# Attention: the left keys of two head groups share one transposed block, and GpSimd adds to the residual four steps behind

### Which function is being tuned?

```python
sm = jnp.einsum('nlhd,nshd->nlhs', q, k) / math.sqrt(D)
sm = jnp.where(causal_mask[None, :, None, :], -jnp.inf, sm)   # first layer only
sm = jax.nn.softmax(sm, axis=-1)
attn = jnp.einsum('nlhs,nshd->nlhd', sm, v)
x = x + attn.reshape(N, L, H * D) @ Wo.T + bo
```

### What was edited?

The third block held 52 keys of one group. It now holds the 52 left keys of group 2q at rows 0 to 51 and those of group 2q+1 at rows 64 to 115, so there are two third blocks for a batch and not four: 10 transposes and not 12, and a third copy of 256 columns and not 512. `prob` keeps the first 256 keys of each group together and the left ones behind them, so the exponential is taken in two instructions, of 208 and of 1024 columns. The rows of the values in the third block are loaded twice (7 transfers a chunk and not 6), with a mask that gives each group its half. GpSimd's addition to the residual lies four steps behind and not three.

```diff
 GS = GH * S
-SPAN = 4 * GS + NK * 128 - GS
+WHOLE = GS // 128 * 128
+LEFT = GS - WHOLE
+SPAN = 4 * WHOLE + 2 * 128
...
-for _k in range(NK):
+for _k, _at in ((0, 0), (1, 0), (2, 0), (2, 64)):
     for _h in range(GH):
         _a, _b = max(128 * _k, S * _h), min(128 * (_k + 1), S * (_h + 1))
         if _a < _b:
-            KEY_ROWS.append((_k, _a - 128 * _k, _b - 128 * _k, _a - S * _h))
+            KEY_ROWS.append((_k, _at + _a - 128 * _k, _at + _b - 128 * _k, _a - S * _h))
...
-            pool.memset(prob[:, :, 4 * GS:SPAN], 0.0).then_inc(padded, 1)
+            pool.memset(prob[:, :, 4 * WHOLE:SPAN], 0.0).then_inc(padded, 1)
...
-            skewed(pool, NIT, NB, (0, masked), (0, biases), ("turn", lambda it: query_lows(it, 0)), (-3, add))
+            skewed(pool, NIT, NB, (0, masked), (0, biases), ("turn", lambda it: query_lows(it, 0)), (-4, add))
...
-                act.activation(prob[:, n % 2, 0:4 * GS], shifted[:, n % 2].rearrange("p h s -> p (h s)"), ACT.Exp, scale=ATT_SCALE).then_inc(a.sem, 1)
+                groups = shifted[:, n % 2].rearrange("p (g j) s -> p g (j s)", g=4)
+                act.activation(left_keys(n)[:, :, 0:LEFT], groups[:, :, WHOLE:GS], ACT.Exp, scale=ATT_SCALE).then_inc(a.sem, 1)
+                act.activation(whole_keys(n), groups[:, :, 0:WHOLE], ACT.Exp, scale=ATT_SCALE).then_inc(a.sem, 1)
...
-                        act.activation(pT[:, k], bank(4 + (NK * n + k) % 2), ACT.Copy).then_inc(af.sem, 1)
+                        cols = 4 * T if k < 2 else 2 * T
+                        act.activation(pT[:, k, 0:cols], bank(4 + (NK * n + k) % 2)[:, 0:cols], ACT.Copy).then_inc(af.sem, 1)
...
-                for grp in range(4):
+                for grp in range(4 if k < 2 else 2):
+                    at = grp * WHOLE + 128 * k if k < 2 else 4 * WHOLE + grp * 128
                     last = pe.transpose(bank(4 + (NK * n + k) % 2)[:, grp * T:(grp + 1) * T],
-                                        prob[:, n % 2, grp * GS + 128 * k:grp * GS + 128 * k + 128], mem.mat("ident"))
+                                        prob[:, n % 2, at:at + 128], mem.mat("ident"))
...
-                        last = pe.matmul(bank(6 + n % 2)[rows, at:at + T], lhs[:, k, rows], pT[:, k, grp * T:(grp + 1) * T],
+                        q = grp if k < 2 else grp // 2
+                        last = pe.matmul(bank(6 + n % 2)[rows, at:at + T], lhs[:, k, rows], pT[:, k, q * T:(q + 1) * T],
...
+    key_of[:, 2] = np.where(np.arange(128) % 64 < LEFT, 256 + np.arange(128) % 64, GH * S)
     v_mask = (key_of[:, :, None] // S == head_of[None, None, :]).astype(np.float32)
+    v_mask[:, 2] *= np.arange(128)[:, None] // 64 == np.arange(128)[None, :] // 32 % 2
```

More of the change, by code:

```diff
@@ L916, in attention_block @@
     d = steps("dve_scores", " ".join(f"max{n} sub{n}" for n in range(NB)))
-    a = steps("act_exp", " ".join(f"exp{n}" for n in range(NB)))
+    a = steps("act_exp", " ".join(f"left{n} exp{n}" for n in range(NB)))
     ef = steps("pe_out", " ".join(f"T{n}0 T{n}1 T{n}2 O{n}" for n in range(NB)))
@@ L931, in by_group, with whole_keys, left_keys @@
         return v.rearrange("p (g j) s -> p g j s", g=4)
+    def whole_keys(n):
+        return prob[:, n % 2, 0:4 * WHOLE].rearrange("p (g s) -> p g s", g=4)
+    def left_keys(n):
+        return prob[:, n % 2, 4 * WHOLE:SPAN].rearrange("p (g s) -> p g s", g=4)
     def n_of(steps, it, name, n, more=""):
```

### What did one profiled run look like?

How to read it: one execution, slowest core, us unless ns; L and a number is a source line. 1 busy time by engine, 2 the same in 40 slices (tenths; PEclk the granted TensorE clock), 3 DMA queues, 4 the chain that set the end, 5 groups by cost and what they waited for, 6 DMA issues and landing times. The chain is left out here.

```text
span 1182.2 us, 24230 instructions
## 1 busy us (share of the span) xinstructions
PE 879.7 (74%) x7408; PEld 612.1 (52%) x7408; DVE 843.6 (71%) x1681; ACT 737.6 (62%) x1276; POOL 399.5 (34%) x464
## 2 busy tenths in 40 slices
PE   2884997789999776999991097976799996593008
PEld 1443676566666575788880043444467674231008
DVE  4898774466666574899992678877677776667884
ACT  2994544667777514888880068834588886277773
POOL 0000001356565247778887000000377773000000
PEclk9997898989999957999996578689899999697558
DMA  9910000111100004655531400000110100000002
GB/s 321 385 56 1 0 0 29 43 45 28 40 21 23 19 31 127 185 167 163 173 108 49 149 1 1 0 1 16 34 45 24 43 23 2 1 0 0 0 0 71
DMA packets 60304, 71.68 MB, mean 61 GB/s; under 512 B 6081, under 2 KB 39297, under 8 KB 60098
## 3 DMA queue, kind: packets, MB, share of 16 engines
q1 hardware_dynamic: 55088, 59.99, 16.7%
q0 software_dynamic: 4992, 10.36, 2.5%
q10 hardware_dynamic: 146, 0.36, 0.1%
HBM read 30.58 MB, written 30.02 MB: 51 GB/s over the span
## 5 line engine op out<-in xcount | busy, mean ns | idle before, releaser
L1038 DVE TENSOR_REDUCE attention<-psum 128x16 f32<-128x1232 f32 x64 | 92.3, 1442 | 106.0 <-PE psum L1177 106.0
L1116 ACT ACTIVATE attention<-psum 128x512 f32<-128x512 f32 x192 | 111.0, 595 | 37.5 <-PE psum L1184 36.9
L1444 POOL DMA_INDIRECT sorted_y<-experts x92 | 109.8, 1193 | 30.2 <-issue 21.6
L1184 PE MATMUL psum<-pack,attention 128*128 128x128 f32 x768 | 113.9, 285 | 7.1 <-ACT attention L1097 1.6
L1200 PE MATMUL psum<-attention 128*32 128x128 f32 x3072 | 112.7, 280 | 6.4 <-ACT attention L1116 0.2
L964 POOL MEMSET attention<- 128x1024 f32 x2 | 1.9, 954 | 331.8 <-POOLq L481 184.6
L1097 ACT ACTIVATE attention<-attention 128x1232 f32<-128x1232 f32 x64 | 78.8, 1232 | 37.8 <-DVE attention L1041 37.7
L1184 PEld LDWEIGHTS psum<-pack,attention 128*128 128x128 f32 x768 | 83.9, 143 | 30.9 <-issue 16.4
L1200 PEld LDWEIGHTS psum<-attention 128*32 128x32 f32 x3072 | 74.7, 110 | 38.1 <-ACT attention L1116 23.9
L1041 DVE TENSOR_TENSOR attention<-psum,attention 128x1232 f32<-128x1232 f32 x64 | 92.3, 1442 | 2.9
L1427 POOL DMA_INDIRECT sorted_h<-experts x64 | 68.0, 1062 | 39.3 <-DVE experts L1515 20.1
(11 more groups left out here) (340 smaller groups left out, 2331.5 us busy)
## 6 DMA issues: line engine op xcount, KB each, us to landing
sorted_h<-time_mix SPq DMA_DIRECT2D x65, 264.0 KB, 3.9
experts<-sorted_h SPq DMA_DIRECT2D x23, 264.0 KB, 3.0
experts<-in_w_moe SPq DMA_DIRECT2D x23, 260.0 KB, 2.8
experts<-in_w_moe SPq DMA_DIRECT2D x23, 256.0 KB, 3.1
attention<-attention SPq DMA_DIRECT2D x16, 154.0 KB
attention<-kv SPq DMA_DIRECT2D x16, 154.0 KB
pack<-in_pack SPq DMA_DIRECT2D x1, 2364.5 KB, 12.7
x_norm<-sorted_y SPq DMA_DIRECT2D x4, 512.0 KB, 5.4
```

Source lines behind the costliest of these rows:

```text
L1038: dve.tensor_reduce(by_group(mx[:, n % 2].unsqueeze(2))[:, :, :, 0], scores, AX.X, ALU.max).then_inc(d.sem, 1)
L1116: act.activation(pT[:, k], bank(4 + (NK * n + k) % 2), ACT.Copy).then_inc(af.sem, 1)
L1184: last = pe.transpose(bank(4 + (NK * n + k) % 2)[:, grp * T:(grp + 1) * T], prob[:, n % 2, grp * GS + 128 * k:grp * GS + 128 * k + 128], m ...
L1444: pool.indirect_dma_start(sorted_y, bass.IndirectOffsetOnAxis(dest[:, n, j:j + 1], 0), y_rows[:, n % YB, j, :], None).then_inc(stored[p], 16)
```

### How fast was the old version?

| | |
|---|---|
| median of 3 runs | 1176.37 us (1175.53 to 1179.09) |
| profiled execution | 1184.0 us, span 1182.2 us |
| PE busy | 879.7 us (74%) |
| VectorE (DVE) busy | 843.6 us (71%) |
| ScalarE (ACT) busy | 737.6 us (62%) |
| GpSimd (POOL) busy | 399.5 us (34%) |

### Faster or slower?

Run time went down by 1.2%.

The changed kernel takes 1165.32 us (1163.81 to 1167.17), the kernel before 1177.73 us beside it. The ratio is 0.9881 with a 95% interval of 0.9852 to 0.9910: faster by 14.0 us ((1 - 0.9881) x 1177.73), with an interval of 10.6 to 17.4 us. The quotient of the two medians alone is 0.9895 (12.4 us), which lies inside it. The prediction had 7.4 us (1176.4 to 1169).

The account below looks back on a forecast made before the run. It took PE with ScalarE's copies to bound the first layer, and the exponential's chain alternating with PE's the second. 1176.4 - 6.5 - 1.5 = 1168.4, taken as 1169 us, range 1164 to 1174.

Parts of the forecast that it names:

- The direction: Whole kernel: faster than before, chance 0.82; within 0.3% 0.13, slower 0.05.
- first term: First layer, ScalarE's third copy of transposed probabilities: halving it to 256 elements gains 0.2 us a batch, 6.5 us.
- two saved transposes: PE in the first layer: two transposes of 0.14 us leave PE, with no separate gain in the sum.
- PE hardly waits for those, so 0 to 1 us: GpSimd's later addition brings keys earlier, but PE hardly waits for keys: 0 to 1 us, left out of the sum.
- the two paths: Second layer: the exponential's chain and PE's alternate over two batches, leaving about 0.04 us a batch, 1.5 us.
- The pair of exponentials: Second layer, exponential to transposes: the split makes this chain 0.13 to 0.2 us longer.
- PE's part: Second layer, PE's chain from transposes to the next scores: 0.21 us shorter.

### Why was the prediction too small?

**The direction and the first term held.** The prediction said that in the first layer the weighing waits for the third copy of transposed probabilities, and that halving it gains 0.2 us a batch, 6.5 us. With the copy back at 512 columns and all else changed, that layer's batch took 4.93 us and not 4.72 us, 0.21 us, and its loop 154.0 us and not 147.7 us, 6.3 us. The prediction also gave the two saved transposes no gain of their own. That was nearly right: with 12 transposes again the ratio to the kernel before was 0.9877, the changed kernel's 0.9881, though the two layers' loops were 1.7 and 1.5 us longer. (Its products are slightly off, 32 x 0.2 is 6.4 us and 32 x 0.04 is 1.3 us, which changes nothing here.)

**The step that failed: "PE hardly waits for those, so 0 to 1 us".** This was the term for GpSimd's later addition, and the sum left it out. The addition moved alone, in the kernel before, made it faster by 5.5 us (1176.04 beside 1181.32 us, ratio 0.9953, 0.9936 to 0.9970). The addition alone put back in the changed kernel left a gain of 6.6 us out of 14.0 (ratio 0.9944 against 0.9881). In GpSimd's order of work the two key masks (0.70 us each) stood behind an addition that waited for the projected rows. In one batch of the kernel before that wait ended at 305.25, the masks ended at 307.04 and the scores started at 307.28. The trace hid it: the idle time before the scores' weight loads is named "issue 0.30", and between 240 and 412 us the groups of the kernel before book only 1.0 of the weight loads' 10.1 us of idle time there, and 0.2 us of the matmuls', to GpSimd:

```profile
L1173 PE MATMUL psum<-attention 128*128 128x308 bf16 x123 | 21.7, 299 | 1.2 <-POOL scores_split L990 0.2 <-issue 0.2
...
L1173 PEld LDWEIGHTS psum<-attention 128*128 128x128 bf16 x121 | 9.5, 97 | 10.1 <-issue 7.0 <-POOL scores_split L990 1.0
```

The sign was in the times: 0.24 us from the end of the last mask to the scores that read it. With the addition moved alone, the scores' weight loads started 0.20 us after the last load of the weighing and not 0.31 us.

**The terms don't add where two chains are level.** The prediction summed the copy and the addition. In the middle turns of the first layer (16 of its 32 batches, which run as a loop) a batch took 5.08 us before, 4.96 us with the addition moved alone, 5.08 us with the rest of the change alone, and 4.72 us with both: 0.12 + 0.00 against 0.36 us. With the old addition, the time from the transposes to the next scores was 3.84 us with either width of the third copy. **This is the main cause of the measured 14 us:** the change shortened both chains that end at the next scores, ScalarE's third copy by 0.2 us and GpSimd's keys by the wait for the projected rows, and PE's loop went from 5.08 to 4.72 us. For the whole time the surplus over the sum of the parts (14.0 against 5.5 + 6.6 = 12.1 us) lies inside the intervals; it is shown by the periods alone. In the last turn GpSimd's chain was shorter, and there the copy gained its share without the addition (5.02 to 4.81 us a batch).

Taken one after another, the parts shorten the first layer's loop like this: 158.5 us before, 156.4 us with the addition moved, 154.0 us with all of the change but the narrower copy, 147.7 us with the copy too. The addition gives 2.1 us, the copy 6.3 us. The 2.4 us between them were no term of the prediction; the two saved transposes are the likely part (with 12 transposes in the changed kernel the loop was 1.7 us longer), but no run parts this step further.

**The second layer: the two paths held, the sizes didn't.** The prediction let the second layer alternate between two paths, one over the exponential to the transposes, one over PE from the transposes to the next scores, and left 0.04 us a batch, 1.5 us. Measured, its loop fell from 140.8 to 135.7 us, 5.1 us. (The 4.45 us a batch of the prediction is one distance; the loop's mean is 140.8 / 31 = 4.54 us.) One batch in a middle turn, before and after:

```profile
900.98 1.09 PE L1184 MATMUL psum<-pack,attention 128*128 128x128 f32 x8
...
904.81 0.69 PE L1177 MATMUL psum<-scores_split 32*128 32x308 f32 x12
```

```profile
899.02 1.09 PE L1196 MATMUL psum<-pack,attention 128*128 128x128 f32 x8
...
902.05 0.38 ACT L1106 ACTIVATE attention<-attention 128x208 f32<-128x208 f32 x1 [0.64 <-DVE attention L1049]
...
902.33 1.04 ACT L1107 ACTIVATE attention<-attention 128x1024 f32<-128x1024 f32 x1
...
902.48 0.69 PE L1188 MATMUL psum<-scores_split 32*128 32x308 f32 x12
```

The pair of exponentials takes 1.32 us for 1.23 us (902.05 to 903.37), 0.09 us more and not 0.13 to 0.2 us. And PE's part, from the start of the transposes to the end of the next scores, fell by 0.37 us and not 0.21 us: 4.52 us before (900.98 to 905.50), 4.15 us after (899.02 to 903.17). In the first and last turn, where it was 4.46 us before and 4.16 us after, it fell by 0.30 us. GpSimd had a share here too: before, the scores at 904.81 started 0.25 us after the end of the last key mask, and the addition moved alone took the loop from 140.8 to 138.1 us, 1.2 us of which lie in one uneven batch at its start. The half sum, (0.37 - 0.09) / 2 = 0.14 us a batch in the middle turns and 0.10 us in the others, is about 3.8 us over 31 batches; the other 1.3 us lie in uneven batches and were not traced singly. With one exponential in the second layer, in the changed kernel, that loop was 135.5 us, so the split had almost no price.

**What this says of the range.** The median of 1165.32 us lies just inside 1164 to 1174, but that is luck: the kernel before took 1177.73 us beside it, and 14.0 us off the 1176.4 us that the prediction started from would be 1162.4 us. Its terms, 6.5 + 1.5 = 8.0 us, are little more than half of the effect.

The Trainium skill, page "Perfetto Trace Analysis", section "GPSIMD Engine Instruction", warns that a GPSIMD instruction's span in a profile is unreliable and that the distance from start to start is the better clock. The trace agrees in a small way: the masks' spans are 0.70 to 0.71 us, their starts lie 0.66 us apart (305.67 and 306.33). So the ends of masks given above are rough. The reading holds from starts alone: in a batch of the changed kernel with the addition put back, the last mask's start lies 0.95 us before the scores in a middle turn (303.11 to 304.06) and 0.76 us in the last turn (378.50 to 379.26), and the 3.84 us above run from start to start.

### What carries over to other kernels?

Before a term is called hidden, follow each input of the instruction at the end of the critical chain, the next scores here, back to its maker, and list how long ago each was ready; here two of them came within about 0.3 us of each other, so they were one bottleneck with two causes, and the change paid fully only because it treated both. An engine that is busy a third of the time can set the pace if a stage that waits stands ahead of one that others need: moving the waiting stage one step later was worth 5.5 us by itself here. "Issue" before an instruction with several waits doesn't rule out that another engine held it up: 0.30 us of it became 0.20 us when GpSimd's addition moved.

### What did the runs show that was not expected?

- In the changed kernel with the addition put back, the same GpSimd chain is about 0.28 us longer in the looped turns than in the last, written-out one (5.08 against 4.81 us a batch): 0.10 us before the addition, 0.18 us between the last mask and the scores. The trace has 32 register instructions on GpSimd's queue at the addition (46 to 65 ns each) and 32 at the second mask (46 to 52 ns), as many as there are looped batches in the two layers; whether they make up the difference was not tried.
- Two exponentials of 208 and 1024 columns have means of 377 and 1042 ns, 1419 ns together, but take 1.32 us from the first start to the last end, as the second starts 0.10 us before the first ends (902.33 against 902.43).
